# Scattering edges from 128 partitions instead of 125, with the columns dealt out anew over the stages

### What is the reference?

```python
xn = layernorm(x)
x = x + gat(xn, edges) + mix0(xn)      # 8 heads: softmax over each node's edges; a lambda-style mixer
x = x + moe(layernorm(x))              # 8 experts, top 1, capacity 977
xn = layernorm(x)
x = x + gcn(xn, edges) + mix1(xn)      # two graph convolutions, tanh; linear attention
x = x + chosen_ffn(layernorm(x))       # the 3124 rows with the highest score go through an MLP
```

### Which lines change?

A scatter now takes a column of all 128 partitions. The slot and row tiles have 128 partitions; GpSimd fills them once at the start, so that partitions 125 to 127 point to 2550 spare slots behind the table. The columns of each stage are dealt out anew: for graph 0 from 340, 110, 75, 42, 108 to 190, 128, 82, 50, 155 (675 to 605 in all, so `Permute` moves 245 in place of 175), for graph 1 from 240, 140, 340, 130 to 120, 170, 360, 150 and 50. In `graph_tables` two columns are sent after each of the 49 gathers, the rest of the 150 after them, and the last 50 in the block that follows.

```diff
-SENT0 = (340, 450, 525, 567, 675)
+SENT0 = (190, 318, 400, 450, 605)
-SENT1 = (240, 380, 720, ET)
+SENT1 = (120, 290, 650, 800, ET)
+
+SPARE = (P - EP) * ET
...
-        self.table = table
+        self.slots, self.table = table, table[0:table.shape[0] - SPARE, :]
...
-            last = self.nc.vector.tensor_copy(out[:, 512 * q:512 * q + w], self.ps_slot[q][0:EP, 0:w])
+            last = self.nc.vector.tensor_copy(out[0:EP, 512 * q:512 * q + w], self.ps_slot[q][0:EP, 0:w])
...
-        pool.indirect_dma_start(out=k.graph[n].table, out_offset=bass.IndirectOffsetOnAxis(ap=k.slot[n][:, c:c + 1], axis=0),
+        pool.indirect_dma_start(out=k.graph[n].slots, out_offset=bass.IndirectOffsetOnAxis(ap=k.slot[n][:, c:c + 1], axis=0),
...
+                for n in range(2):
+                    pool.iota(k.slot[n][:, :], [[P - EP, ET]], base=SLOTS[n] - EP, channel_multiplier=1).then_inc(spare_ok, 1)
+                    pool.memset(k.row[n][:, :], 0.0).then_inc(spare_ok, 1)
...
+                dve.wait_ge(spare_ok, 4)
...
-                scatter(pool, k, 1, SENT1[2], SENT1[3])
+                    scatter(pool, k, 1, SENT1[2] + 2 * t, SENT1[2] + 2 * t + 2)
+                scatter(pool, k, 1, SENT1[2] + 2 * NB, SENT1[3])
...
+            @block.gpsimd
+            def _(pool):
+                scatter(pool, k, 1, SENT1[3], SENT1[4])
...
-        k.graph = [Graph(dram(f"sorted{n}", [SLOTS[n], 1])) for n in range(2)]
+        k.graph = [Graph(dram(f"sorted{n}", [SLOTS[n] + SPARE, 1])) for n in range(2)]
...
-        k.slot[1], k.row[1] = sb("slot1", [EP, ET], I32), sb("row1", [EP, ET])
+        k.slot[1], k.row[1] = sb("slot1", [P, ET], I32), sb("row1", [P, ET])
```

More of the change, by code:

```diff
@@ L532, in rank_edges @@
         slots_ok, degrees_ok, degrees_ps = ph.sem("slots_ok"), ph.sem("degrees_ok"), ph.sem("degrees_ps")
+        spare_ok = ph.sem("spare_ok")
         x_in, x_zero, block1_ok, block1_out = ph.sem("x_in"), ph.sem("x_zero"), ph.sem("block1_ok"), ph.sem("block1_out")
@@ L570, in _ @@
                 dve.wait_ge(loaded, 32)
+                dve.wait_ge(spare_ok, 4)
                 for n in range(2):
+                    row = k.row[n][0:EP, :]
                     link(v.tensor_single_scalar(part_i[:, :], key_i[n][:, :], P - 1, ALU.bitwise_and))
@@ L574, in _ @@
                         link(v.tensor_copy(lo[:, :], part_i[:, :]))
-                    link(v.tensor_scalar(k.row[n][:, :], part_i[:, :], 1.0, None, ALU.add))
+                    link(v.tensor_scalar(row, part_i[:, :], 1.0, None, ALU.add))
                     link(v.tensor_copy(work.place[0][:, :], key_i[1 - n][:, :]))
-                    link(v.scalar_tensor_tensor(out=k.row[n][:, :], in0=work.place[0][:, :], scalar=256.0, in1=k.row[n][:, :],
+                    link(v.scalar_tensor_tensor(out=row, in0=work.place[0][:, :], scalar=256.0, in1=row,
                                                 op0=ALU.mult, op1=ALU.add))
@@ L754, in take_apart @@
                     link(v.tensor_copy(lo, whole_i[:, :]))
-                link(v.tensor_copy(edge_i[:, :], k.row[0][:, :]))
+                link(v.tensor_copy(edge_i[:, :], k.row[0][0:EP, :]))
                 link(v.tensor_scalar(part_i[:, :], edge_i[:, :], 8, 1023, ALU.logical_shift_right, ALU.bitwise_and))
@@ L763, in _ @@
                 link(v.tensor_tensor(high_n, high_n, tile, ALU.add))
-                link(v.tensor_single_scalar(part_i[:, :], k.slot[0][:, :], 7, ALU.arith_shift_right))
+                link(v.tensor_single_scalar(part_i[:, :], k.slot[0][0:EP, :], 7, ALU.arith_shift_right))
                 link(v.tensor_copy(tile, part_i[:, :]))
-                link(v.tensor_single_scalar(part_i[:, :], k.slot[0][:, :], P - 1, ALU.bitwise_and))
+                link(v.tensor_single_scalar(part_i[:, :], k.slot[0][0:EP, :], P - 1, ALU.bitwise_and))
                 link(v.tensor_copy(pos, part_i[:, :]))
@@ L2610, in gps_block_kernel @@
             k.mixw, k.mixb = (until_ordered.enter_context(nc.sbuf_tensor(s, d, F32)) for s, d in (("mixw0", [P, DC, D]), ("mixb0", [1, D])))
-            k.slot[0] = until_ordered.enter_context(nc.sbuf_tensor("slot0", [EP, ET], I32))
-            k.row[0] = until_ordered.enter_context(nc.sbuf_tensor("row0", [EP, ET], F32))
+            k.slot[0] = until_ordered.enter_context(nc.sbuf_tensor("slot0", [P, ET], I32))
+            k.row[0] = until_ordered.enter_context(nc.sbuf_tensor("row0", [P, ET], F32))
             rank_edges(nc, k)
```

### Where does the old version spend its time?

One profiled execution on the slowest core, in us unless ns is written; L12 is line 12 of the kernel. 1 busy time (PEld: TensorE's weight loads), 2 busy tenths in 40 slices (PEclk: granted clock), 3 DMA queues, 4 the chain that ended last, 5 costly groups with the idle time before them and its releaser, 6 DMA issues. The chain is left out here.

```text
span 7745.8 us, 77644 instructions
## 1 busy us (share of the span) xinstructions
PE 3740.4 (48%) x17799; PEld 2635.4 (34%) x17799; DVE 3688.9 (48%) x9895; ACT 876.3 (11%) x2426; POOL 4999.4 (65%) x4431
## 2 busy tenths in 40 slices
PE   3461097760466666624994026333332333335545
PEld 1131054220344444414562014333332333332533
DVE  9992146891677777772012824222223222223511
ACT  0000031000122222212110012000000000001201
POOL 0687777887777777756776272777775777772022
PEclk9865598655677777765997567555555555555568
DMA  1000111000333333431331110111113111112013
GB/s 42 1 1 1 9 35 33 4 1 1 90 93 92 92 92 92 88 59 34 80 71 39 26 9 12 26 26 26 26 26 28 26 26 26 26 26 9 0 59 85
DMA packets 261836, 297.82 MB, mean 38 GB/s; under 512 B 125164, under 2 KB 194984, under 8 KB 261656
## 3 DMA queue, kind: packets, MB, share of 16 engines
q0 software_dynamic: 159456, 211.48, 15.6%
q1 hardware_dynamic: 102200, 84.17, 3.7%
HBM read 243.73 MB, written 49.94 MB: 38 GB/s over the span
## 5 line engine op out<-in xcount | busy, mean ns | idle before, releaser
L507 POOL DMA_INDIRECT sorted<-row,slot x1525 | 2098.8, 1376 | 853.1 <-issue 764.8
L1310 POOL DMA_INDIRECT conv_got<-gcn_table,conv_slot x1760 | 1675.4, 952 | 725.7 <-issue 535.8
L1337 PE MATMUL conv_ps_sum<-conv_got,conv_member 128*128 128x64 f32 x3520 | 863.6, 427 | 1415.5 <-DMA conv_got<-gcn_table,conv_slot 1415.5
L1337 PEld LDWEIGHTS conv_ps_sum<-conv_got,conv_member 128*128 128x128 f32 x3520 | 783.6, 327 | 1495.6 <-issue 1441.9
L1411 POOL DMA_INDIRECT attend_got<-hs,other x928 | 1028.8, 1109 | 338.1 <-issue 269.9
L1352 DVE TENSOR_TENSOR work<-work,conv_ps_sum 128x64 f32 x1760 | 384.4, 218 | 1613.2 <-PE conv_ps_sum L1337 1486.9
L1499 PE MATMUL attend_ps_sum<-attend_got,attend_memberF 128*128 128x264 f32 x1856 | 666.2, 520 | 451.9 <-DVE attend_got L1553 246.9
L1499 PEld LDWEIGHTS attend_ps_sum<-attend_got,attend_memberF 128*128 128x128 f32 x1856 | 450.8, 255 | 614.6 <-DVE attend_got L1553 523.2
L1325 ACT COPY conv_slot<-other 128x4 int32 (+1 forms) x440 | 84.3, 193 | 2167.7 <-DMA conv_got<-gcn_table,conv_slot 2089.0
L1329 DVE TENSOR_TENSOR conv_member<-ramp,local 128x512 f32<-128x512 f32 x440 | 310.3, 706 | 0.1
L1808 POOL DMA_INDIRECT chosen_rows<-work,choose_place x49 | 48.2, 983 | 367.5 <-DVEq L2399 352.9
(11 more groups left out here) (521 smaller groups left out, 6341.7 us busy)
## 6 DMA issues: line engine op xcount, KB each, us to landing
conv_got<-gcn_table,conv_slot POOLq DMA_INDIRECT x1760, 2.4
sorted<-row,slot POOLq DMA_INDIRECT x1525, 2.6
experts_w<-in_L_ffn_w SPq DMA_DIRECT2D x16, 1024.0 KB
attend_got<-hs,other POOLq DMA_INDIRECT x928
X<-in_x SPq DMA_DIRECT2D x2, 6144.0 KB
expert_rows<-route_zero SPq DMA_DIRECT2D x1, 7808.0 KB, 29.2
hs<-l_rows SPq DMA_DIRECT2D x48, 132.0 KB
experts_x<-expert_rows SPq DMA_DIRECT2D x16, 384.0 KB
```

The costliest lines, as they stand in the source:

```text
L507: pool.indirect_dma_start(out=k.graph[n].table, out_offset=bass.IndirectOffsetOnAxis(ap=k.slot[n][:, c:c + 1], axis=0), in_=k.row[n][:, c: ...
L1310: pool.indirect_dma_start(out=self.got[b][:, j, :], out_offset=None, in_=self.table, in_offset=bass.IndirectOffsetOnAxis(ap=self.slot[b][: ...
L1337: last = self.nc.tensor.matmul(ps_sum[j][:, 0:self.width], self.member[b][:, j, :], self.got[b][:, j, :], start=True, stop=True)
```

### How fast was the old version?

| what | value |
|---|---|
| busy share of the span: PE, DVE, ACT, POOL | 48%, 48%, 11%, 65% |
| scatters of columns, count and mean of one | 1525, 1376 ns |
| shortest and median scatter | 1182 ns, 1187 ns |
| GpSimd idle before scatters, released by "issue" | 764.8 us in 1519, the longest 229.4 us |
| TensorE in `order`, wait for the reload of the scattered slots | 18.5 us |
| median time from a scatter's issue to its landing | 2.6 us |

### What happened to the run time?

The kernel now needs 6.7% less time.

The changed kernel takes 7229.7 us (median of 4 runs, 7218.87 to 7233.07) against 7751.41 us beside it: a ratio of 0.9326, with a 95% interval of 0.9311 to 0.9341. That is 522 us less; the prediction said 7220.

A forecast was written before the change was run, and what follows sets the result against it. GpSimd's column scatters were taken to set the end of four stages. Rank, order, experts, graph tables and the stages with more columns summed to about minus 530 us, giving 7220 us, range 7180 to 7270.

The forecast's parts named there:

- The price of a column: GpSimd's scatters: 1.19 us from 125 partitions, 0.97 with 128 rows; with the gap a column falls from 1.54 to 1.30 us.
- A price of 1.8 us: Strongest way to slower: 4-byte scatters with spare slots, 2.1 us with the gap, giving 8000 us; slower had chance 0.02.
- a full 128 rows is the cheap case: Scatter price by rows: 0.97 us at 128, against 1.19 from 125 partitions and 1.57 at 106, although its rows are longer.
- Rank: End of rank: 150 columns fewer; the 190 end some 15 us after VectorE's last operation at 631: minus 245 us.
- Order: Order sends 275 columns instead of 348: tail minus 172 us; 70 more permuted columns, reload wait mostly hidden: plus 40.
- Experts and graph tables: Experts: 468 us of columns against 524, minus 40; graph tables: columns between gathers, beside other work and next block, minus 118.
- Stages with more columns: Attention-table blocks, mix and route: columns rise by about the factor the cost falls, plus 5 us.

### Why was the prediction right?

**The cause.** Before, GpSimd's column scatters ended rank, order, the experts and a block of the graph tables alone, with VectorE idle for 264, 178, 54 and 121 us. The change makes a column cheaper (1.54 to 1.29 us with its gap in the experts) and moves columns away from those tails. The four waits fell from 616 us together to 19; of that gain 51 us were lost again to the columns that `order` now permutes and 33 to the later convolutions. Neither part is enough: with 128 rows and the old deal the kernel took 0.967 of the time before, with the new deal and 125 rows 0.961, with both 0.933. With 128 rows alone VectorE still waited 132 us at the end of rank and 151 at the end of order; with the deal alone it waited 63 us in route and 86 after the experts, since those stages had been given more columns. The two gains do not add up stage by stage. In rank they overlap (132 us with 128 rows alone, 234 with the deal alone, 264 together: VectorE's own end is the floor), while in route and experts the cheaper column turns the deal's loss of 79 us into a gain of 46.

**The price of a column: right.** The prediction read it from 49 neighbouring scatters, which take 0.97 us with 128 rows and 1.57 with the 106 of the last. The scatter came out at 0.971 us. A price of 1.8 us, at which the prediction saw the kernel become slower, did not come. Its reading, that a full 128 rows is the cheap case, was too narrow. With eight row counts in turn, 126, 120 and 112 rows took 0.98, 0.98 and 0.95 us, 125 took 1.18, and 127 took 2.54: the price falls as the largest divisor of the row count that is at most 16 rises. The rows divided by that divisor order the prices as well: 7 to 9 cost 0.95 to 0.99 us, 25, 31, 53 and 127 cost 1.18, 1.33, 1.56 and 2.54. A line of 0.87 us plus 0.013 us for each of these rows, an estimate from these eight prices, meets them all within 0.05 us. These counts do not tell the two readings apart.

By the Trainium skill, "DMA: Bandwidth & Descriptors", section "Why a DMA increments its semaphore by 16 and not by 1", a transfer is spread over the largest number of DMA engines, at most 16, that divides the size of the slowest dimension on both of its sides. The order of the eight prices agrees with that rule; how many engines each scatter used was not read from a trace.

**Rank: right in kind, mis-sized.** The prediction let GpSimd finish its 190 columns 15 us after VectorE, at 646 us, and put the stage at minus 245 us (its 15 us off the old wait of 263.7 would be minus 249). GpSimd finished at 547.6 us, 84 us before the barrier, and the stage lost 263.7 us, all that VectorE had waited. With the new deal alone, at the old price, the same columns ended at 656.9 us; so the cheaper column was credited with 11 us there, and it was worth 109. The step that failed is the density beside VectorE's scans: in the same 100 us 65 scatters fitted instead of 32, two in each 3.12 us turn of VectorE's loop instead of one, because a scatter there took 1.04 or 1.47 us instead of 2.82. A column became 0.22 us cheaper in quiet stretches and 1.56 us cheaper beside that loop (half of a 3.12 us turn). Since VectorE ended only at 631 us, the 98 us by which GpSimd was earlier than predicted became only 19 us of the stage.

**Order: right.** The sum was minus 172 for the tail and plus 40 for the 70 more columns that VectorE and TensorE permute, so minus 132; it measured minus 123.5. The sort behind the permutation began 234.8 us after the stage's start instead of 183.8, so plus 51. The term was short by 11 us: VectorE and TensorE went through a column at the rate that had been read (59 in 50 us), but TensorE still waited 11.2 us for the reload, where the 18.5 us before had been counted as nearly all saved.

**Experts and graph tables: right.** Minus 40 was expected for the experts and minus 118 for the tables. From the end of route's first block to the end of the experts it measured minus 52, close to VectorE's old wait of 53.9 us there; the tables' first block lost 114.9. Two columns fit after each gather: GpSimd's waits there fell from 172.5 to 42.5 us and VectorE's rate held (130 instructions in 50 us, as before). The last 50 columns ran beside a block that, with what follows up to the convolutions, became 6.9 us longer.

**Stages with more columns: right that they matter little.** The prediction put the attention tables, mix and route at plus 5 us together. Route's first block grew from 219.4 to 225.3 us, and the attention tables with the mix shrank by 12: minus 6 together.

**What was missed.** Everything from the first convolution on, where nothing was changed, took 33 us longer. It is in the convolutions' gathers: their busy time on GpSimd rose from 1675.4 to 1707.5 us. The median gather rose from 944 to 952 ns, and 8 ns on each of 1760 gathers make 14 us of it. The two parts of the change alone, run on one chip, differ in the same place: 1731.7 us with 128 rows and the old deal, 1694.5 with the new deal and 125 rows. The cause is not shown. That the sum of the terms (minus 530) came within 8 us of the measured minus 522 is partly luck: rank, the experts and the stages with more columns gave 42 us more than expected, and the convolutions and some smaller terms lost 53.

### What carries over to other kernels?

When work in the background of a stage outlasts it, the tail is the price per piece times the number of pieces left, so measure both parts alone before calling one of them the gain: here they gave 3.3% and 3.9%, and 6.7% together. For an indirect scatter from GpSimd try a row count with a divisor close to 16 (14 to 16 were the cheap ones here), and look in the trace for a neighbour with another count, since a full and a cut one often stand side by side; a few idle rows can be cheaper than none. Price such instructions where they will run: beside one VectorE loop the saving was 1.56 us a column, in a quiet stretch 0.22, and in the sort 0.10.

### What did the runs show of the hardware that had not been expected?

- One row less than 128 is the worst case that was measured: 2.54 us at 127 rows against 0.99 at 128.
- The size of a row made no difference to GpSimd's time here: 128 rows took 0.97 us with 1 KB and with 4 bytes a row, and 106 rows took 1.57 and 1.56.
- Beside VectorE's loop of scan, compare, and add with multiply (3.12 us a turn), a 125-row scatter took 2.82 us and a 128-row one 1.04 and 1.47 in turn. Later, beside the end of the sort, where VectorE was busy 50.00 of 50 us, a single scatter lasted 82 us before and 100 us after. The Trainium skill, "SBUF — State Buffer", section "Who interferes with whom", says that GpSimd and VectorE share a port pair as an exclusive lock and that GpSimd's descriptor writing can be starved by it. The stretched scatters agree with that in direction; no run here shows which VectorE instruction held what.
- The DMA engines' share in the sort fell from 0.05 to 0.01, with 0.44 scatters a microsecond before and 0.46 after: at nearly the same rate, scatters of 125 rows kept the DMA engines busier than those of 128.
- The convolutions' gathers went from a median of 944 to 952 ns in the kernels whose scatters have 128 rows and whose tables have spare slots, and stayed at 944 with the deal alone. Rounding the tables up to whole 4096-byte blocks did not bring it back (955 ns). No run separates the 128 rows from the spare slots, and why a later, untouched gather becomes dearer is open.
